# Three raw weight tiles, and the first two chunks split by k tiles, in a two-layer graph convolution

**Profile.** The page is one execution under the profiler, slowest core; times in us unless marked ns, Lnnn a source line. Parts: engine busy times, 40 slices in busy tenths (PEclk is TensorE's granted clock), DMA queues, the critical chain, the costliest instruction groups (busy, mean ns, idle before and its releaser), DMA issues.

```text
span 813.4 us, 10351 instructions
## 1 busy us (share of the span) xinstructions
PE 797.8 (98%) x3623; PEld 661.9 (81%) x3623; DVE 417.1 (51%) x463; ACT 352.0 (43%) x373; POOL 8.4 (1%) x13
## 2 busy tenths in 40 slices
PE   8899999999999999999999999999999999999995
PEld 6678888888888888888888888888888888888884
DVE  6664545444454444444544456463655656365562
ACT  5554444444444344434445344443444444443441
POOL 0000000000000000000000000000000000000000
PEclk9999999999999999999999999999999999999998
DMA  9694654546546555464646566576666647566640
GB/s 354 219 340 149 222 181 156 206 155 208 172 162 220 167 187 174 158 229 157 215 159 222 191 234 228 173 249 225 234 216 233 243 160 257 206 232 229 233 131 26
DMA packets 48399, 164.91 MB, mean 203 GB/s; under 512 B 5632, under 2 KB 5760, under 8 KB 48384
## 3 DMA queue, kind: packets, MB, share of 16 engines
q1 hardware_dynamic: 48240, 164.45, 58.2%
q10 hardware_dynamic: 144, 0.26, 0.1%
HBM read 156.31 MB, written 8.39 MB: 202 GB/s over the span
## 4 chain that ended last, share of the span: by engine, by line
issue 99%; POOL 0%; POOLq 0%; ACT 0%; ACTq 0%; DVE 0%
POOL rstd L521 0%; POOLq L519 0%; ACT norm L324 0%; ACTq L49 0%; POOLq L521 0%; DVE shift L457 0%; POOL minus_half L517 0%; POOLq L697 0%
## 5 line engine op out<-in xcount | busy, mean ns | idle before, releaser
L388 DVE TENSOR_TENSOR chunk_lo<-raw,chunk_hi 128x1024 fp32r<-128x1024 f32 (+1 forms) x257 | 312.4, 1220 | 332.0 <-ACT chunk_hi L259 331.1
L259 ACT ACTIVATE chunk_hi<-raw 128x1024 fp32r<-128x1024 f32 x255 | 270.4, 1061 | 399.6 <-PE acc L530 380.7
L528 PE MATMUL acc<-chunk_hi,x_hi 128*128 128x512 f32 x510 | 199.1, 390 | 4.3 <-DVE x_lo L388 4.3
L528 PE MATMUL acc<-chunk_hi,z_hi 128*128 128x512 f32 x512 | 199.8, 390 | 0.0
L530 PE MATMUL acc<-chunk_hi,z_lo 128*128 128x512 f32 x512 | 199.3, 389 | 0.0
L529 PE MATMUL acc<-chunk_lo,z_hi 128*128 128x512 f32 x512 | 199.2, 389 | 0.0
L529 PE MATMUL acc<-chunk_lo,x_hi 128*128 128x512 f32 x510 | 198.5, 389 | 0.0
L530 PE MATMUL acc<-chunk_hi,x_lo 128*128 128x512 f32 x510 | 198.4, 389 | 0.0
L528 PEld LDWEIGHTS acc<-chunk_hi,x_hi 128*128 128x128 f32 x510 | 95.8, 188 | 25.8 <-DVE x_lo L388 6.0
L530 PEld LDWEIGHTS acc<-chunk_hi,z_lo 128*128 128x128 f32 x512 | 96.1, 188 | 20.1
L529 PEld LDWEIGHTS acc<-chunk_lo,z_hi 128*128 128x128 f32 x512 | 96.1, 188 | 19.6
(11 more groups left out here) (63 smaller groups left out, 371.4 us busy)
## 6 DMA issues: line engine op xcount, KB each, us to landing
raw<-adj_t SPq DMA_DIRECT2D x255, 512.0 KB, 3.4
feat_raw<-x_t SPq DMA_DIRECT2D x8, 512.0 KB, 4.6
h_t<-act_t SPq DMA_DIRECT2D x8, 512.0 KB, 3.8
feat_raw<-h_t SPq DMA_DIRECT2D x8, 512.0 KB, 6.3
res_h<-h_t SPq DMA_DIRECT2D x8, 512.0 KB, 5.7
res_x<-x_t SPq DMA_DIRECT2D x8, 512.0 KB, 6.8
out<-norm SPq DMA_DIRECT2D x16, 256.0 KB, 2.1
x_raw<-x_rows SPq DMA_DIRECT2D x15, 256.0 KB, 6.4
```

Source lines behind the costliest of these rows:

```text
L259: nc.scalar.activation(chunk_hi[c % RING][:], raw[c % RING][:], ACT.Copy).then_inc(hi_ready, 1)
L388: return nc.vector.tensor_tensor(out=out_lo, in0=src, in1=hi.bitcast(F32), op=ALU.subtract)
L528: nc.tensor.matmul(dst, sh, mh, start=start, stop=False)
```

**Timings so far.**

- time, median of 3 runs: 815.43 us (814.71 to 817.12)
- profiled execution, its own time: 815.23 us
- profiled execution, span: 813.4 us
- TensorE busy: 797.8 us, 98% of the span
- VectorE busy: 417.1 us, 51%
- ScalarE busy: 352.0 us, 43%
- granted TensorE clock, mean: 0.996 of full
- DMA: 203 GB/s on average

**Task.**

```python
def _graph_conv(feats, adj, W, b):
    agg = adj @ feats
    cat = jnp.concatenate([feats, agg], axis=-1)
    return jax.nn.relu(jnp.einsum('nd,df->nf', cat, W) + b)
h = _graph_conv(x, adj, W1, b1)
out = jax.nn.relu(_graph_conv(h, adj, W2, b2) + h)
return _layernorm(x + out, axis=-1)
```

**Patch.** Each of layer 1's weight slices gets a raw tile of its own with a semaphore of its own, its load waits for nothing, and the loads stand behind chunks 4, 6 and 8. (The fourth slice, loaded much later, reuses tile 0 and waits for the first split.) The splits of the weights move with them by two chunks. The first two chunks (HEAD = 2) of adjacency and of x are loaded, split and multiplied one k tile at a time: ScalarE makes the high parts of each tile of adjacency and then of x, but for the first tile of x, which VectorE copies; VectorE makes the low parts in the same order.

```diff
-    WEIGHTS_AT = {6: 0, 8: 1, 10: 2}
+    WEIGHTS_AT = {4: 0, 6: 1, 8: 2}
+    HEAD = 2
...
-        w_raw = sb("w_raw", [P, HALVES, D])
+        w_raw = [sb(f"w_raw{i}", [P, HALVES, D]) for i in range(3)]
...
+        def load_x_tile(engine, c, j):
+            landed = (x_head_landed[c], x_landed[c])[j]
+            engine.dma_start(x_raw[c][:, j, :], x_rows[c, :, j, :]).then_inc(landed, 16)
...
             def load_weights(w, part, n):
-                if n:
-                    sp.wait_ge(w_lo_ready, n)
-                sp.dma_start(w_raw[:], w[part]).then_inc(w_landed, 16)
+                if n == 3:
+                    sp.wait_ge(w_lo_ready, 1)
+                sp.dma_start(w_raw[n % 3][:], w[part]).then_inc(w_landed[n], 16)
...
             def load_first():
-                sp.dma_start(raw[0][:, 0, :], adj_t[0, 0, :, 0, :]).then_inc(head_landed, 16)
-                sp.dma_start(raw[0][:, 1, :], adj_t[0, 0, :, 1, :]).then_inc(raw_landed[0], 16)
-                for c in range(1, CHUNKS):
+                for c in range(HEAD):
+                    for j, landed in enumerate((head_landed[c], raw_landed[c])):
+                        sp.dma_start(raw[c][:, j, :], adj_t[0, c, :, j, :]).then_inc(landed, 16)
+                        if c:
+                            load_x_tile(sp, c, j)
+                for c in range(HEAD, CHUNKS):
                     load_chunk(adj_t[0, c], c, c)
                     load_x(c)
...
             def split_first():      # ScalarE
+                for c in range(HEAD):
+                    for j in range(CK):
+                        head_high(c, j)
+                        if c or j:
+                            x_head_high(c, j)
+                for c in range(HEAD, CHUNKS):
                     chunk_high(c, c)
                     x_high(c)
...
-            act.dma_start(x_raw[0][:], x_rows[0]).then_inc(x_landed[0], 16)
+            for j in range(CK):
+                load_x_tile(act, 0, j)
...
             def split_first():      # VectorE
                 nc.vector.memset(warm[:].bitcast(F32), 1.0).then_inc(warm_ready, 1)
-                dve.wait_ge(x_landed[0], 16)
-                nc.vector.tensor_copy(x_hi[:, 0:CK, :], x_raw[0][:]).then_inc(x_head_ready, 1)
...
+                dve.wait_ge(x_head_landed[0], 16)
+                nc.vector.tensor_copy(x_hi[:, 0, :], x_raw[0][:, 0, :]).then_inc(x_first_ready, 1)
+                for c in range(HEAD):
+                    for j in range(CK):
+                        head_low(c, j)
+                        x_head_low(c, j)
+                for c in range(HEAD, CHUNKS):
                     chunk_low(c, c)
                     x_low(c)
...
             def aggregate_first():      # TensorE
...
+                for c in range(HEAD):
+                    for j in range(CK):
+                        if c == 0 and j == 0:
+                            continue
+                        pe.wait_ge((head_lo_ready, lo_ready)[j], c + 1)
+                        pe.wait_ge((x_head_lo_ready, x_lo_ready)[j], c + 1)
+                        for half in range(HALVES):
+                            k, g = c * CK + j, slice(half * P, (half + 1) * P)
+                            last = product(acc[:, half, :], (x_hi[:, k, g], x_lo[:, k, g]),
+                                           (chunk_hi[c][:, j, :], chunk_lo[c][:, j, :]), False, False)
+                    last.then_inc(chunk_used, 1)
```

More of the change, by code:

```diff
@@ L102, in graph_resnorm_kernel @@
         raw_landed = [sem(f"raw_landed{i}") for i in range(RING)]
-        head_landed = sem("head_landed")
+        head_landed = [sem(f"head_landed{i}") for i in range(HEAD)]
+        x_head_landed = [sem(f"x_head_landed{i}") for i in range(HEAD)]
         head_hi_ready = sem("head_hi_ready")
@@ L106, in graph_resnorm_kernel @@
         x_landed = [sem(f"x_landed{i}") for i in range(RING)]
-        x_head_ready = sem("x_head_ready")
+        x_first_ready = sem("x_first_ready")
+        x_head_hi_ready = sem("x_head_hi_ready")
+        x_head_lo_ready = sem("x_head_lo_ready")
         x_hi_ready = sem("x_hi_ready")
@@ L111, in graph_resnorm_kernel @@
         const_landed = sem("const_landed")
-        w_landed = sem("w_landed")
+        w_landed = [sem(f"w_landed{n}") for n in range(4)]
         feat_landed = sem("feat_landed")
@@ L270, in x_high, with head_high, x_head_high @@
                                      ACT.Copy).then_inc(x_hi_ready, 1)
+            def head_high(c, j):
+                landed, ready = ((head_landed[c], head_hi_ready), (raw_landed[c], hi_ready))[j]
+                act.wait_ge(landed, 16)
+                nc.scalar.activation(chunk_hi[c][:, j, :], raw[c][:, j, :],
+                                     ACT.Copy).then_inc(ready, 1)
+            def x_head_high(c, j):
+                landed, ready = ((x_head_landed[c], x_head_hi_ready), (x_landed[c], x_hi_ready))[j]
+                act.wait_ge(landed, 16)
+                nc.scalar.activation(x_hi[:, c * CK + j, :], x_raw[c][:, j, :],
+                                     ACT.Copy).then_inc(ready, 1)
             def weights_high(n):
-                act.wait_ge(w_landed, 16 * (n + 1))
+                act.wait_ge(w_landed[n], 16)
                 if n == 3:
                     act.wait_ge(feat_used, self_split(0, BLOCKS - 1) + 1)
-                nc.scalar.activation(w_hi[W_SLOT[n]][:], w_raw[:], ACT.Copy).then_inc(w_hi_ready, 1)
+                nc.scalar.activation(w_hi[W_SLOT[n]][:], w_raw[n % 3][:],
+                                     ACT.Copy).then_inc(w_hi_ready, 1)
             def agg_high(b):
@@ L395, in x_low, with head_low, x_head_low @@
             def x_low(c):
[L396 to L399, removed]
+                dve.wait_ge(x_hi_ready, c + 1)
                 at = slice(c * CK, (c + 1) * CK)
                 low(x_lo[:, at, :], x_raw[c % RING][:], x_hi[:, at, :]).then_inc(x_lo_ready, 1)
+            def head_low(c, j):
+                hi, ready = ((head_hi_ready, head_lo_ready), (hi_ready, lo_ready))[j]
+                dve.wait_ge(hi, c + 1)
+                low(chunk_lo[c][:, j, :], raw[c][:, j, :], chunk_hi[c][:, j, :]).then_inc(ready, 1)
+            def x_head_low(c, j):
+                if c == 0 and j == 0:
+                    dve.wait_ge(x_first_ready, 1)
+                elif j == 0:
+                    dve.wait_ge(x_head_hi_ready, c)
+                else:
+                    dve.wait_ge(x_hi_ready, c + 1)
+                ready = (x_head_lo_ready, x_lo_ready)[j]
+                low(x_lo[:, c * CK + j, :], x_raw[c][:, j, :],
+                    x_hi[:, c * CK + j, :]).then_inc(ready, 1)
             def weights_low(n):
@@ L405, in weights_low @@
                 at = W_SLOT[n]
-                low(w_lo[at][:], w_raw[:], w_hi[at][:]).then_inc(w_lo_ready, 1)
+                low(w_lo[at][:], w_raw[n % 3][:], w_hi[at][:]).then_inc(w_lo_ready, 1)
             def agg_low(b):
@@ L543, in warm_up, with first_pass @@
                     nc.tensor.matmul(back[:, 0:2, :], warm[:, 0:P], warm[:], start=True, stop=True)
+            def first_pass(v, moving, start=False):
+                for half in range(HALVES):
+                    nc.tensor.matmul(acc[:, half, :], v[:, 0, half * P:(half + 1) * P],
+                                     moving[:, 0, :], start=start, stop=False)
             def aggregate_first():
                 pe.wait_ge(head_hi_ready, 1)
[L548 to L552, removed]
@@ L553, in aggregate_first @@
-                pe.wait_ge(head_lo_ready, 1)
[L554 to L568, removed]
+                pe.wait_ge(x_first_ready, 1)
+                first_pass(x_hi, chunk_hi[0], start=True)
+                pe.wait_ge(head_lo_ready, 1)
@@ new lines, in aggregate_first @@
+                first_pass(x_hi, chunk_lo[0])
+                pe.wait_ge(x_head_lo_ready, 1)
+                first_pass(x_lo, chunk_hi[0])
+                for c in range(HEAD):
+                    for j in range(CK):
+                        if c == 0 and j == 0:
+                            continue
+                        pe.wait_ge((head_lo_ready, lo_ready)[j], c + 1)
+                        pe.wait_ge((x_head_lo_ready, x_lo_ready)[j], c + 1)
+                        for half in range(HALVES):
+                            k, g = c * CK + j, slice(half * P, (half + 1) * P)
+                            last = product(acc[:, half, :], (x_hi[:, k, g], x_lo[:, k, g]),
+                                           (chunk_hi[c][:, j, :], chunk_lo[c][:, j, :]), False, False)
+                    last.then_inc(chunk_used, 1)
```

**Outcome.** Run time went down by 0.6%.

The changed kernel takes 810.58 us (median of 4 runs, 810.31 to 811.66), beside 815.38 us for the kernel before (4 runs, 814.71 to 817.12). The ratio is 0.994, with a 95% interval of 0.9922 to 0.9958: faster by 4.8 us, where 3.3 us were forecast. The profiled execution took 810.66 us, with a span of 808.9 us, 4.5 us less than the one before.

A forecast was written before the change was run, and what follows sets the result against it. TensorE was taken to bound the kernel, busy 797.8 of 813.4 us. Gains of 2.6 + 0.85 us, less a little for more instructions and smaller transfers, made about 3.3 us: 812.2 us predicted, range 810.9 to 814.0.

The forecast's parts named there:

- Both waits should go: 2.6 us: First row block, before chunks 9 and 11: a raw tile per weight slice removes both waits, 2.6 us on TensorE's path.
- The head keeps 0.85 us: First chunks: chunk 1's 1.33 us wait goes, but chunk 2, ready only near 11.95 us, leaves 0.85 us gained.
- The first matmul stays near 5.2 us: Start of the kernel: the first matmul, released by the split of the first adjacency tile, stays near 5.2 us.
- The feared way: Head loads at half of 409 GB/s, chunk 2 2 us later, weight waits moved earlier: about 816.6 us; slower had 0.03.

**Why the forecast was right in direction and too small.**

**The main cause is the queue that stood.** One raw tile for three weight slices made SyncE, which issues all loads in order, wait for a split before slices 1 and 2, at 24.36 and 33.48 us, and the chunks behind them came late. Each split stood behind the splits of a further chunk (slice 1's behind chunk 9's), so for some 6 us, from 27.12 to 33.48, the queue sent nothing, though the buffers of the next chunks were free. With nothing changed but a tile each and no wait, the kernel took 811.04 us beside 815.89 (ratio 0.9947, 0.9926 to 0.9968): as much as the whole change, 810.58 beside 815.38. With the tile and the waits put back and the slices left at their early places it took 815.96 beside 815.73: moving the wait does not remove it.

**"Both waits should go: 2.6 us" named the right mechanism and mis-sized its term.** It should have been 3.7 us. The two waits were added up as the rows list them, 1.92 and 0.71 us, but an idle time counted from a modelled end (0.39 us after the start) leaves out that the next matmul would have started after 0.227 us, and that the first one after a wait is followed after 0.34 us. From start to start they cost 2.19 and 0.98 us. And a third wait behind the same slices, listed with 0.29 us and costing 0.57, was not seen, because the rows were read only to 43 us. A second trace of the unchanged kernel gave 3.82 us for these stalls, with one of 0.21 us at chunk 13 among them. Of the 4.5 us between the two traces 3.74 are this term; the forecast's whole sum was 3.3.

**"The head keeps 0.85 us" did not hold.** The expected mechanism is there: chunk 1 no longer waits, and a new wait stands before chunk 2. But chunk 2 came later than assumed. Its adjacency reached ScalarE at 9.37 us, not 9.07, and the DMA moved 337 to 366 GB/s between 5 and 8 us in four traces with the finer head, against 402 to 412 in four traces with the coarse one. Chunk 2 began at 11.98 to 12.37 us with the finer head and at 12.19 to 12.99 with the coarse one; the trace that the forecast used was the latest of the four. So the 0.65 us by which chunk 2 began sooner in the changed kernel (12.34 for 12.99) are in part luck of that trace. With the head alone the kernel took 816.03 us beside 815.73, ratio 1.0004 (0.9992 to 1.0017): as long as the queue stands, chunk 9 comes when the queue lets it (at 32.83 us beside 32.91), and being early only lengthens the wait. Without the waits the head gains nothing that the four traces show by the end of the first block: ScalarE took its result out at 60.27 and 60.33 us with the finer head, at 59.99 and 60.30 with the coarse one. The medians with it are still some tenths of a microsecond lower (810.22 and 810.58 us for 810.92 and 811.04, from three series, with intervals of their ratios that overlap). About as much stands at the end of the program, where the last transposes waited 1.6 us in all four traces with the finer head and 2.0 in all four with the coarse one; the forecast had no term for it, and its cause is not shown.

**"The first matmul stays near 5.2 us"** was a little off: it came at 4.78 us, 0.46 sooner. Little of that was left at the second k tile, which waited for its split and began at 6.92 us for 7.11, and none at chunk 2, which waited for its own.

**The feared way, that waits move to earlier chunks with less lead,** did not come: with a tile each, no chunk from 3 on waited, with the slices at either place.

**What stays open.** The medians differ by 4.8 us, while the traced executions differ by 4.5 us (first trace) and, for the second trace of the kernel before beside the tiles alone, by 4.1 us of span (813.4 and 809.3). The times of the kernel before run from 813.7 to 819.1 us, those of the kernels without the waits from 809.9 to 811.9 us. The granted clock that is on record for each execution tells part of it. Of 44 executions of the kernel before for which it is on record, the 20 of up to 815.3 us show 0.995 to 0.997, the 24 longer ones 0.991 to 0.996, and three of the four above 818 us 0.991; the 18 without the waits show 0.995 to 0.997. A mean clock lower by 0.005 is worth, by an estimate from these figures, 0.005 of 817 us, or 4 us, as much as those three took longer. So in some executions the standing queue seems to cost clock as well, as it did in the execution traced with the tile and the waits put back. That is not shown: both traced executions of the kernel before took 815.2 us, none of its longer ones was traced, and one of 818.51 us shows 0.995.

**What to carry to other kernels.**

A queue that issues loads in order passes a wait for a small buffer on to every large load behind it; look for loads whose buffer is reused once or twice, and give them a buffer each before anything finer is tried. Gains ahead of a point that is set by a queue are lost there, so take away the last such wait first. Price a stall of TensorE from the start of one matmul to the start of the next, less the step in a full stream, and read a head from more than one trace.

**What the runs showed of the hardware.**

The clock: with the one tile and its waits put back and the slices at their early places, in an execution whose span was 815.3 us, TensorE stood from about 31.9 to 35.2 us, and the granted clock fell from 1.00 to 0.5 (1.2 of 2.4 GHz) at about 34 us and came back at about 40.9 us, when it had been busy again for 5.7 us. In between, matmuls started 0.43 us apart instead of 0.227, which cost some 2.7 us beyond the wait (the sum of the steps from 35.17 to 40.87 us, less 0.227 each). Waits of 1.69 and 1.92 us in the kernel before, and of 2.33 us with the finer head and the weights as before, brought no such fall.

The loads: with the finer head chunk 1's adjacency comes in two loads of 256 KB (chunk 0's did before too), and x of both chunks in loads of 128 KB, with rows of 2 and 1 KB. The rate between 5 and 8 us was then 337 to 366 GB/s, and 402 to 412 without, while the DMA engines were busy throughout in either (share 1.01 to 1.04). By the Trainium skill, "DMA: Bandwidth & Descriptors", section "Bandwidth", smaller transfers reach less of the peak; the runs here agree in direction, and show no case to compare with its table, which is for single transfers issued from GpSimd.
